# Value matmuls in two 64-row halves, and filler matmuls in one block behind every fourth step

## What was changed

The value matmuls of a step become four instead of two: rows 0 to 63 of keys go to bank 0 of PV and rows 64 to 127 to bank 1. PV so holds one chunk instead of two. VectorE takes a chunk out with a copy of bank 0 and an addition of bank 1, and the values of the next chunk wait until that is done. The filler of four steps is issued in one block behind steps 3, 7, 11, ... of each head, and in the last two heads from step 15 on.

```diff
+BLOCK = 4
 def pace():
-        start = 0 if h // 2 + 1 <= LAST else 14
+        start = 0 if h // 2 + 1 <= LAST else 12
         spent = 0
-        s = start
+        s = start + BLOCK - 1
         for c, n in cells:
             for k in range(n):
                 while s < STEPS - 1 and spent >= total * (s + 1 - start) / (STEPS - start):
-                    s += 1
+                    s += BLOCK
                 quota[STEPS * h + s] += 1
                 spent += c
             ends.append(STEPS * h + s)
 def values(q, n):
-        if p == 0 and c >= 2:
-            q.wait_ge(sem["chunk_free"], c - 1)
+        if p == 0 and c >= 1:
+            q.wait_ge(sem["chunk_free"], c)
...
         for i in range(2):
-            mm = q.matmul(cols(PV, c % 2, 512)[0:65, :], v4[:, h % 4, 2 * p + i, :],
-                          cols(PT[n % 3], i, 512), start=(p == 0 and i == 0),
-                          stop=(p == 7 and i == 1))
+            for r in range(2):
+                mm = q.matmul(cols(PV, r, 512)[0:65, :],
+                              v4[64 * r:64 * (r + 1), h % 4, 2 * p + i, :],
+                              cols(PT[n % 3], i, 512)[64 * r:64 * (r + 1), :],
+                              start=(p == 0 and i == 0), stop=(p == 7 and i == 1))
 def take_chunk(q, c):
         j = c // 2
         q.wait_ge(sem["chunk_done"], c + 1)
-        q.tensor_copy(cols(raw[j % 2], c % 2, 512)[0:65, :], cols(PV, c % 2, 512)[0:65, :]
-                      ).then_inc(sem["chunk_free"])
+        to = cols(raw[j % 2], c % 2, 512)[0:65, :]
+        q.tensor_copy(to, cols(PV, 0, 512)[0:65, :])
+        q.drain()
+        q.tensor_tensor(to, cols(PV, 1, 512)[0:65, :], to, ALU.add).then_inc(sem["chunk_free"])
```

## The program it belongs to

```python
mod = silu(c) @ wmod                       # six rows: sa, ca, ga, sb, cb, gb
h = layernorm(x) * (1 + ca) + sa
Q, K, V = h @ wq + bq, h @ wk + bk, h @ wv + bv
Q, K, V = (a.reshape(16, 2048, 64) for a in (Q, K, V))   # 16 heads, a plain reshape
attn = softmax(Q @ K.T / 8)
ctx = (attn @ V).reshape(2048, 1024)
out = layernorm(ctx @ wo + bo + h) * gamma + beta
x = x + ga * out
h = layernorm(x) * (1 + cb) + sb
w = softmax(h @ gate_w + gate_b); w = w * (w >= 0.1); w = w / sum(w)
x = x + gb * sum(w[:, e:e+1] * (h @ expert_w[e] + expert_b[e]) for e in range(8))
```

## Baseline

| | before |
|---|---|
| median of 3 runs | 1352.21 us |
| the profiled execution | 1354.07 us, span of its slowest core 1352.4 us |
| TensorE busy | 1194.4 us (88%) |
| VectorE busy | 703.0 us (52%) |
| ScalarE busy | 537.7 us (40%) |
| first and last head steps, from the trace | about 120 us to about 850 us |
| from 300 to 500 us | TensorE 196.1, ScalarE 149.3, VectorE 116.4 us busy of 200 |
| from 850 us to the end (experts) | TensorE 469.4 us busy of 502 |

### Its profile

How to read it: one execution, slowest core, us unless ns; L and a number is a source line. 1 busy time by engine, 2 the same in 40 slices (tenths; PEclk the granted TensorE clock), 3 DMA queues, 4 the chain that set the end, 5 groups by cost and what they waited for, 6 DMA issues and landing times.

```text
span 1352.4 us, 17103 instructions; the slowest of 8 cores (1332.4 to 1352.4 us)
## 1 busy us (share of the span) xinstructions
PE 1194.4 (88%) x6124; PEld 510.6 (38%) x6124; DVE 703.0 (52%) x845; ACT 537.7 (40%) x598; POOL 68.9 (5%) x78
## 2 busy tenths in 40 slices
PE   0156989999999999999997989899999999999992
PEld 0043433434434434344343323343344444444440
DVE  3344578575475574754852444574643333333575
ACT  0002756776776777777665779300000000000000
POOL 2000112000000000000000101000000000000000
PEclk9987999999999999999998989899999999999996
DMA  9992544112121121111104631163030320000156
GB/s 196 219 195 89 146 125 145 48 56 79 40 79 56 48 73 47 42 62 33 40 28 83 132 79 50 32 141 63 0 63 0 63 45 18 1 0 0 43 176 217
DMA packets 48531, 103.18 MB, mean 76 GB/s; under 512 B 17441, under 2 KB 17441, under 8 KB 48450
## 3 DMA queue, kind: packets, MB, share of 16 engines
q0 software_dynamic: 19296, 42.03, 15.6%
q1 hardware_dynamic: 29154, 60.06, 14.6%
HBM read 110.29 MB, written 16.91 MB: 94 GB/s over the span
## 4 chain that ended last, share of the span: by engine, by line
PE 71%; DMA 15%; DVE 5%; DVEq 3%; issue 2%; SPq 2%; ACT 1%; ACTq 0%
PE P L585 28%; PE P L541 17%; PE P L529 10%; PE P L460 7%; DMA mod<-wmod 4%; PE P L492 3%; PE P L471 3%; DMA out<-xr 2%; DMA rbc<-recips 2%; DMA out<-xin 2%; DMA xin<-x 2%; DMA recips<-rc 1%; DVEq L646 1%; DMA sumc<-raw 1%; ACT PT L410 1%
## 5 line engine op out<-in xcount | busy, mean ns | idle before, releaser
L410 ACT ACTIVATE PT<-P 128x1024 bf16<-128x1024 f32 x512 | 519.5, 1023 | 195.1 <-PE P L531 192.2
L541 PE MATMUL P<-PT,Vt 128*65 128x512 bf16 x1024 | 323.6, 398 | 0.0
L934 DVE SCALAR_TENSOR_TENSOR facc<-P,wgate,facc 128x1024 bf16<-128x1024 f32 x112 | 143.8, 1284 | 203.9 <-PE P L585 202.6
L541 PEld LDWEIGHTS P<-PT,Vt 128*65 128x65 bf16 x1024 | 72.6, 111 | 119.2 <-issue 119.0
L585 PE MATMUL P<-wk_sb,h2T 128*128 128x512 bf16 x512 | 115.1, 383 | 0.0
L585 PE MATMUL P<-wq_sb,h2T 128*128 128x512 bf16 x512 | 111.6, 379 | 0.0
L585 PE MATMUL P<-wv_sb,h2T 128*128 128x512 bf16 x512 | 110.8, 379 | 0.0
L585 PE MATMUL P<-wo_sb,h2T 128*128 128x512 bf16 x512 | 110.8, 379 | 0.0
L529 PE MATMUL P<-Qn,Kt 64*128 64x512 bf16 x256 | 100.0, 391 | 3.4 <-ACT PT L410 3.4
L529 PE MATMUL P<-Qx,Kt 64*128 64x512 bf16 x256 | 101.1, 395 | 1.8 <-ACT PT L410 1.8
L531 PE MATMUL P<-Qn,Kt 64*128 64x512 bf16 x256 | 101.1, 395 | 0.0
(11 more groups left out here) (122 smaller groups left out, 959.9 us busy)
## 6 DMA issues: line engine op xcount, KB each, us to landing
mod<-wmod POOLq DMA_DIRECT2D x32, 512.0 KB, 5.1
xin<-x SPq DMA_DIRECT2D x16, 512.0 KB, 6.2
mod<-wmod SPq DMA_DIRECT2D x16, 512.0 KB, 10.6
xr<-x SPq DMA_DIRECT2D x16, 512.0 KB, 3.4
rbc<-recips SPq DMA_DIRECT2D x32, 256.0 KB, 3.6
xnew<-xr SPq DMA_DIRECT2D x16, 512.0 KB, 3.1
wq_sb<-ew POOLq DMA_DIRECT2D x2, 2048.0 KB, 15.3
wk_sb<-ew POOLq DMA_DIRECT2D x2, 2048.0 KB, 15.9
```

Source lines behind the costliest of these rows:

```text
L410: q.activation(PT[n % 3][:, :], S[n % 2][:, :], AF.Exp, bias=-3.0, scale=0.125).then_inc(sem["exp_done"])
L541: mm = q.matmul(cols(PV, c % 2, 512)[0:65, :], v4[:, h % 4, 2 * p + i, :], cols(PT[n % 3], i, 512), start=(p == 0 and i == 0), stop=(p == ...
L934: q.scalar_tensor_tensor(acc, ps[:, :], w, acc, ALU.mult, ALU.add).then_inc(sem["job_free"])
```

## Timing with the edit

New time over old: 1.0689, so slower.

The kernel after takes 1444.72 us (median; 1440.54 to 1522.26, 4 runs) against 1350.49 us of the kernel before on the same chip: 1.0689 times as long, 95% interval 1.0649 to 1.073, +94 us. The comparison leaves out executions in which half of the chip ran at a lower clock, which is why a highest time can lie far above the median. The span of the slowest core in the profiled execution was 1445.1 us.

What follows compares the result with a forecast made beforehand. TensorE set the pace before; afterwards ScalarE idle (+10 us), chunk waits (+65 us) and the last two heads (+7 us) were to outweigh its gain. Of +70 to +80 us it took 70: 1422 us, range 1375 to 1465 us.

Steps and rivals of the forecast that it cites:

- +7 us in the last two: Last two heads of attention: the change was claimed to add some 7 us there.
- One wait per chunk of 0.8 to 3.3 us, of which 0.4 us hides: 1.2 us net at 56 chunks, +65 us: Attention: next values wait while VectorE empties ended units, then copies and adds; 0.4 us hides behind the exponential; +65 us.
- Blocks of four starve ScalarE and cost 10 us: Attention: two score tiles cover two exponentials of 1.05 us, a block lasts 2.0 us; ScalarE idles, about +10 us.
- TensorE alone would gain some 80 us: Attention, 14 heads: four steps with filler would fall from 5.5 to 4.8 us if only TensorE counted.
- The 0.1 us lost per change between 64-row and 128-row work: TensorE in attention: each passage between 64-row and 128-row work loses 0.1 us, if a 512-column pass is about 0.21 us.
- The opposing way: Attention: VectorE runs well ahead, scores follow faster, half of TensorE's gain stays: 1315 us; faster by over 0.5% given 14%.

## Review

### Why the prediction was right, and which terms were off

The kernel with value halves and blocks of four was forecast at 1422 us, within 1375 to 1465 us, and slower with a chance of 80%. It took 1444.72 us, against 1350.49 us. The direction and the cause held. The terms of the forecast (waits for the chunk, +65 us in 14 heads and +7 us in the last two, and +10 us for blocks that leave ScalarE idle) add up to 82 us, of which it took 70; +94 us were measured. Two of these terms were mis-sized, in opposite directions. With the chunk taken ahead of the filler units the kernel is 3 us faster than before with 13 us of the wait left, so halves and blocks without the wait stand at -16 us where +10 us was forecast, and the wait at about +110 us where +72 us was. That the two errors partly cancel, and the time came within 23 us, is luck.

**Main cause, shown: each chunk of 512 queries has to be taken out of PV before the next may start, and VectorE comes to it late.** TensorE waits 108.3 us for the addition, at 63 of 64 chunks. With the same instructions of VectorE in another order, the chunk ahead of the filler units, that wait fell to 12.9 us and the kernel took 1347.96 us: 95 us less waiting, 97 us less time. The measured times and waits side by side, in us ("rest" is the time against the kernel before, less the wait; "busy at half clock" is how long TensorE was busy in the heads of the profiled execution while its granted clock was 0.50; in the kernel before it was 36 us):

| what was changed | time | against before | wait for the chunk | rest | busy at half clock |
|---|---|---|---|---|---|
| the change: halves, blocks of 4 | 1444.7 | +94 | 108 | -14 | 69 |
| the same, chunk taken first | 1348.0 | -3 | 13 | -16 | 23 |
| halves, blocks of 2 | 1409.4 | +59 | 106 | -47 | 62 |
| halves alone | 1457.6 | +107 | 102 | +5 | 72 |
| halves alone, chunk taken first | 1419.2 | +71 | 75 | -4 | 45 |
| one chunk in PV alone, 128 rows | 1401.2 | +53 | 55 | -2 | 59 |
| blocks of 4 alone | 1342.4 | -8 | 0 | -8 | 24 |

Without blocks the wait has two parts. One chunk in place of two makes TensorE wait 55 us with 128-row values and one copy. The addition behind the copy adds 47 us (102.2 less 55.1). A block of four can hide nearly all of it, but not in the order in which the change leaves VectorE's program: the units that end in the block stand ahead of the chunk.

**"One wait per chunk of 0.8 to 3.3 us, of which 0.4 us hides: 1.2 us net at 56 chunks, +65 us" was sized too low in what it costs.** The idle time was nearly right: 1.6 us on average was forecast, and it is 1.72 us (108.3 / 63), from 0.2 to 7.9 us. But the forecast counted three quarters of it, while taking 95 us of wait away gave 97 us. Two readings fit, and no run separates them. In the first, nothing of the wait was hidden: TensorE's waits for exponentials are 23.9 us with the chunk wait and 24.7 us without. In the second, about as much was hidden as forecast (0.4 us at 56 chunks, 22 us), and a cost that the sum had no term for took it back: the clock. Behind each of the eight chunk waits of more than 3 us the granted clock of TensorE is down to half, 1.2 GHz. The kernel after, by stretches (us, TensorE's busy time and instructions, then the other engines, then granted clock, DMA share, GB/s):

```profile
578.00:582.50 4.50, 0.00 (x0) 0.00 (x0) 4.12 (x4) 0.87 (x1) 1.60 (x1) 0.85 0.00 0
582.60:587.50 4.90, 4.88 (x23) 2.03 (x24) 0.20 (x1) 2.78 (x3) 0.00 (x0) 0.50 0.03 2
587.50:590.00 2.50, 2.50 (x22) 1.88 (x22) 0.49 (x1) 0.29 (x1) 0.00 (x0) 0.90 0.39 105
590.00:592.00 2.00, 1.81 (x18) 0.71 (x14) 0.20 (x1) 1.74 (x2) 0.00 (x0) 1.00 0.00 0
```

TensorE had done nothing for 4.9 us. In the stretch that follows its clock is 0.50 and the scores of two steps are 1.28 us apart, where they are 0.65 us apart at full clock. Its timeline there:

```profile
583.88 1.09 PE L545 MATMUL P<-PT,Vt 64*65 64x512 bf16 x4
584.73 0.63 PE L531 MATMUL P<-Qx,Kt 64*128 64x512 bf16 x1
...
586.01 0.63 PE L531 MATMUL P<-Qx,Kt 64*128 64x512 bf16 x1
...
587.46 2.38 PE L462 MATMUL P<-hT,wk_sb 128*128 128x256 bf16 x18
```

From the first values after the wait to the next block it took 4.84 us (582.62 to 587.46); after the wait of 1.87 us at 609.87 the same work took 2.85 us (to 612.72), at full clock. Such a loss is about 2 us. The mean granted clock from 300 to 700 us is 0.95 in the kernel after and 1.00 with the chunk taken first. Over all the heads TensorE was busy at half clock for 69 us in the kernel after and for 23 us with the chunk taken first. Work at half clock takes about twice as long (1.28 us against 0.65 us above), so an estimate of what the clock has in the 97 us is half of the difference, 23 us, at most. By the same working it has at most 17 us in the +94 us.

**"Blocks of four starve ScalarE and cost 10 us" had the mechanism right and the size and sign wrong.** The mechanism is there: with the chunk first, ScalarE sits idle 1.63 us behind a block and TensorE then waits for an exponential 114 times, 24.7 us in all. The cycle was put at 3.6 us plus filler and is 3.3 us plus filler (5.40 us with 18 filler matmuls, 2.07 us), because exponentials back to back are 0.94 us apart and not 1.05 us. So blocks of four with the halves are worth about -15 us next to their chunk wait (with up to 7 us of the clock in it, by the last column of the table), and alone they made the kernel 8 us faster.

**"TensorE alone would gain some 80 us" was a bound, and most of it goes where the forecast said.** A step without filler fell from 0.87 us (blocks alone) to 0.65 us (halves). With blocks of two, which the two score tiles cover, 47 us of it reach the time; with blocks of four some 15 us. What is missing there is lost while ScalarE runs dry behind the blocks. Halves without blocks gain nothing: +5 us net of the wait, against -2 us with one chunk and 128-row values. Each step then still changes twice between 64-row and 128-row work; in that profile the filler starts 0.53 us behind the start of the values, where scores start 0.43 us behind it.

**The 0.1 us lost per change between 64-row and 128-row work held.** Scores to values are 0.32 us apart where the values have 128 rows and 0.21 to 0.23 us where they have 64. The Trainium skill, TensorEngine Tiling (Array Packing), Key Properties, says that changing the tiling mode drains TensorE; the trace agrees, with 0.1 us lost at a change.

The opposing way, in which the chunk is out within the block and half of TensorE's gain stays (1315 us), is half true. The first condition came about once the order was changed; the gain did not stay, as ScalarE had no scores to work on, and the time was 1348 us. Why blocks alone gain 8 us stays open. Two things stand in that profile: TensorE was busy at half clock for 24 us in place of 36, worth at most 6 us, and its waits for VectorE in the heads are some 5 us shorter. No run isolates them. Whether blocks of two with the chunk taken first would be faster was not tried.

### What to carry to other kernels

Splitting an accumulation over two banks to pack the array spends the second buffer, and doubles the passes that empty it: compare the emptying time, with everything that stands ahead of it in that engine's program, with the work that the matmul engine has to put over it. When work is gathered into blocks, look at the order in which the emptying engine meets the results: here one swap of two statements was worth 97 us of 1445. And where a saving on the matmul engine is to be kept, a block of filler may last no longer than the engine that is fed in between has buffered work for, here two exponentials. With 128-row values, where TensorE set the pace anyway, the same blocks cost nothing (1342.4 us).

### What the runs showed that was not expected

A copy on VectorE took three times its time beside a GpSimd operation, twice among the eight copies of its line. Kernel after, timeline (start us, us, engine, line, work):

```profile
577.48 2.12 POOL L381 TENSOR_TENSOR xr<-xr,BETGA 128x1024 f32<-128x1024 f32 x1 [27.63 <-DMA xr<-x]
...
578.09 2.06 DVE L710 COPY Qx<-Qn 64x2048 bf16<-64x2048 bf16 x1
580.16 0.69 DVE L711 COPY Qx<-Qn 64x2048 bf16<-64x2048 bf16 x1
581.02 0.69 DVE L735 COPY raw<-P 65x512 f32<-65x512 f32 x1 [0.17 <-issue]
581.79 0.69 DVE L737 TENSOR_TENSOR raw<-P,raw 65x512 f32<-65x512 f32 x1
...
582.62 0.64 PE L545 MATMUL P<-PT,Vt 64*65 64x512 bf16 x2 [4.88 <-DVE raw L737]
```

The first copy ends 0.55 us after GpSimd's operation does (579.60), so nearly all of it seems to run only then; the second, without a neighbour, takes 0.69 us. The Trainium skill, SBUF — State Buffer, Who interferes with whom, says that VectorE and GpSimd share a pair of ports as an exclusive lock, and that when VectorE is in a two-port mode, which a copy can enter, the second to start is blocked for the whole of the first; the rows agree. The blocks moved this copy under GpSimd's operation: in the kernel before, all eight copies of this line take 0.69 us, while with blocks alone two of them take 2.46 and 2.08 us. Where the copy takes 0.69 us in the kernel after (at 370.48 and 473.52), the chunk wait behind it is 3.51 us; here it is 4.88 us.

The clock itself was the second surprise: one wait of 4.9 us is followed by 5.4 us at 1.2 GHz (granted clock 0.50 from 582.6 to 588.0 us), so a long wait is paid for again by the work behind it. The wait of 1.87 us at 609.87 was followed by full clock.
